# Four value tiles side by side in the first chunk, x in order on one queue, and the last FFN tile by halves

**Profiler page.** The page is one execution under the profiler, slowest core; times in us unless marked ns, Lnnn a source line. Parts: engine busy times, 40 slices in busy tenths (PEclk is TensorE's granted clock), DMA queues, the critical chain, the costliest instruction groups (busy, mean ns, idle before and its releaser), DMA issues.

```text
span 1264.7 us, 18811 instructions; the slowest of 8 cores (1260.0 to 1264.7 us)
## 1 busy us (share of the span) xinstructions
PE 1226.7 (97%) x5990; PEld 582.0 (46%) x5990; DVE 793.5 (63%) x1360; ACT 418.1 (33%) x579; POOL 318.2 (25%) x350
## 2 busy tenths in 40 slices
PE   3998999999999999999999999999999999999996
PEld 1443554554645544444444444444444444444442
DVE  4770397785876867843863674387357666665633
ACT  1330331422423324322322332231144344433442
POOL 3000403314123032032103102211324433443333
PEclk9999999999999999999999999999999999999998
DMA  8998513312224051243123203225963444434231
GB/s 179 194 172 147 168 33 82 119 34 86 82 59 134 9 118 50 84 101 125 42 51 110 99 10 100 92 77 82 202 176 130 136 128 120 139 129 120 87 129 67
DMA packets 95153, 132.86 MB, mean 105 GB/s; under 512 B 67520, under 2 KB 67520, under 8 KB 92240
## 3 DMA queue, kind: packets, MB, share of 16 engines
q1 hardware_dynamic: 91600, 107.54, 29.1%
q0 software_dynamic: 3168, 23.07, 10.9%
q10 hardware_dynamic: 288, 1.05, 0.3%
HBM read 96.48 MB, written 42.21 MB: 110 GB/s over the span
## 4 chain that ended last, share of the span: by engine, by line
PE 97%; DVE 1%; DMA 1%; issue 0%; another core or an unknown queue 0%; POOL 0%; ACT 0%; DVEq 0%; POOLq 0%; ACTq 0%
PE ps_s L506 35%; PE ps_o L553 34%; PE ps_v L630 9%; PE ps_k L600 9%; PE ps_r L615 9%; PE ps_e L553 1%; DMA xr<-xin 1%; DVE st L770 0%; DVE st L771 0%; PE ps_o L485 0%; POOL x1b L474 0%; ACT zb L726 0%; DVE zb L957 0%; ACT gT L693 0%
## 5 line engine op out<-in xcount | busy, mean ns | idle before, releaser
L506 PE MATMUL ps_s<-ln1T,K_sb 128*128 128x512 bf16 (+2 forms) x2304 | 446.4, 357 | 2.5 <-ACT gT L693 1.4
L553 PE MATMUL ps_o<-V_sb,gT 128*128 128x512 bf16 x1984 | 433.1, 379 | 4.5 <-DMA V_sb<-vv 3.4
L506 PEld LDWEIGHTS ps_s<-ln1T,K_sb 128*128 128x128 bf16 x2304 | 225.8, 98 | 222.0 <-issue 5.6
L553 PEld LDWEIGHTS ps_o<-V_sb,gT 128*128 128x128 bf16 x1984 | 193.3, 98 | 236.7 <-issue 5.7
L693 ACT ACTIVATE gT<-ps_s 128x512 bf16<-128x512 f32 (+2 forms) x288 | 158.3, 550 | 280.0 <-PE ps_s L506 279.8
L861 DVE TENSOR_TENSOR tmp<-gT 128x512 f32<-128x512 bf16 (+2 forms) x279 | 188.4, 676 | 71.5 <-ACT gT L693 56.0
L869 DVE TENSOR_TENSOR acc<-acc,tmp 128x512 f32<-128x512 f32 (+2 forms) x279 | 177.0, 634 | 0.9
L393 POOL TENSOR_TENSOR st<-st,half 128x1 f32<-128x1 f32 x62 | 44.3, 715 | 429.4 <-DVE st L823 339.2
L630 PE MATMUL ps_v<-Wv_sb,kaT 128*128 128x512 bf16 x512 | 115.7, 379 | 0.0
L615 PE MATMUL ps_r<-Wr_sb,xrT 128*128 128x512 bf16 x512 | 115.7, 379 | 0.0
L600 PE MATMUL ps_k<-xkT,Wk_sb 128*128 128x512 bf16 x512 | 111.8, 379 | 0.0
(11 more groups left out here) (94 smaller groups left out, 691.2 us busy)
## 6 DMA issues: line engine op xcount, KB each, us to landing
x1s<-yb SPq DMA_DIRECT2D x32, 512.0 KB, 3.0
x1b<-x1s SPq DMA_DIRECT2D x32, 512.0 KB, 3.2
out<-x1b SPq DMA_DIRECT2D x32, 512.0 KB, 2.7
xr<-xin SPq DMA_DIRECT2D x31, 512.0 KB, 4.9
xa<-xin SPq DMA_DIRECT2D x27, 512.0 KB, 5.8
ln2d<-ln2b SPq DMA_DIRECT2D x33, 256.0 KB, 2.2
K_sb<-kT POOLq DMA_DIRECT2D x8, 1024.0 KB, 35.3
V_sb<-vv POOLq DMA_DIRECT2D x8, 1024.0 KB, 82.6
```

The source lines that it names most:

```text
L506: i = pe.matmul(ps_s[use % 3][:, 0:COLS[c]], K_sb[:, o + d * 512:o + d * 512 + 128], ln1T[:, d * 512:d * 512 + COLS[c]], start=(d == 0), s ...
L553: i = pe.matmul(bank[:, h * 512:(h + 1) * 512], gT[:, s * 512 + o:s * 512 + o + 128], V_sb[:, s * D + h * 512:s * D + (h + 1) * 512], star ...
```

**Starting point.**

| what | before |
|---|---|
| median of three runs | 1268.85 us |
| the profiled execution's own time | 1265.8 us |
| its span on the slowest core | 1264.7 us |
| TensorE (PE) busy | 1226.7 us, 97% |
| VectorE (DVE) busy | 793.5 us, 63% |
| ScalarE (ACT) busy | 418.1 us, 33% |
| GpSimd (POOL) busy | 318.2 us, 25% |
| TensorE's longest wait for V | 3.4 us, once |
| TensorE's waits for gelu in the score stages | 1.4 us in all |
| cores, shortest to longest span | 1260.0 to 1264.7 us |

**Task.**

```python
def attn(x, K, V):                      # K, V: 4096 x 1024
    g = gelu(x @ K.T)                   # exact gelu
    w = g / norm(g, axis=-1) * sqrt(4096)
    return w @ V

def ffn(x, W_r, W_k, W_v, mu_r, mu_k):  # 1024 x 1024 weights
    x_prev = shift rows down by one (zero row first)
    xr = mu_r * x + (1 - mu_r) * x_prev
    xk = mu_k * x + (1 - mu_k) * x_prev
    k_act = square(relu(xk @ W_k.T))
    return sigmoid(xr @ W_r.T) * (k_act @ W_v.T)

x = inputs                              # 4 x 8192 x 1024, float32
x = x + layernorm(attn(layernorm(x), K, V))
x = x + layernorm(ffn(layernorm(x), ...))
```

**Modification.** Four things are changed. The first chunk's four tiles go side by side, the second of them starting late because its bank is the one that the sums of squares use; the order of the other engines follows. The four first x tiles are all issued by SyncE, in order. The last FFN tile is computed, gated and finished in two halves of columns, with two stores. VectorE's halo sums stand at 5, 3 and 0 key blocks in the tiles of a chunk, instead of 5, 2 and 2.

```diff
 def halo_keys(c, w):
-    o = 9 * (c - HALO)
-    first, last = ((o, o + 5), (o + 5, o + 7), (o + 7, o + 9))[w]
-    return range(first, min(last, NSB))
+    o = 8 * (c - HALO)
+    return (range(o, o + 5), range(o + 5, o + 8), ())[w]
...
-            ps_e = ps(ectx, "ps_e", [128, 1024], F32)
-        SIDE = 3
+            ps_e = [ps(ectx, f"ps_e{i}", [128, 1024], F32) for i in range(2)]
...
         def attn_bank(n):
-            return (ps_o[1], ps_e)[n] if n < 2 else ps_o[n % 2]
+            return ps_e[n] if n < 2 else ps_o[n % 2]
...
 # SyncE (the two x loads taken off ScalarE's queue)
             sp.dma_start(out=xr[0], in_=xin[0:128, :]).then_inc(s_xr[0], 16)
+            sp.dma_start(out=xr[1], in_=xin[128:256, :]).then_inc(s_xr[1], 16)
             sp.dma_start(out=yb[0], in_=xin[256:384, :]).then_inc(s_x0[0], 16)
+            sp.dma_start(out=yb[1], in_=xin[384:512, :]).then_inc(s_x0[1], 16)
...
 # GpSimd
             for c in range(NCH):
+                if c == 1:
+                    attn_root(0, 2)
+                    residual(2)
+                    ln2_root(0, 1)
...
                     attn_root(0, 1)
                     residual(1)
                     ln2_root(0, 0)
-                    attn_root(0, 2)
-                    residual(2)
-                    ln2_root(0, 1)
                     continue
...
 # TensorE, first chunk's values
                     for j in range(6):
-                        for w in range(SIDE):
+                        for w in (0, 2, 3):
                             values(0, w, range(4 * j, 4 * j + 4))
-                    for w in range(SIDE):
+                        if j == 0:
+                            square_sums(0)
+                            continue
+                        if j == 1:
+                            pe.wait_ge(s_l2, 1)
+                            values(0, 1, range(4))
+                        values(0, 1, range(4 * j, 4 * j + 4))
+                    for w in range(4):
                         values(0, w, range(24, NSB))
-                    pe.wait_ge(s_yat, 1)
-                    values(0, 3, range(NSB))
                     continue
...
 # TensorE, last FFN tile: the 8 blocks of one column half, then of the other
+                    if u == 31:
+                        for h in range(2):
+                            for di in range(8):
+                                i = pe.matmul(ps_v[1][:, h * 512:(h + 1) * 512], ...)
+                            i.then_inc(p_v, 1)
+                        continue
...
 # ScalarE
+                    if c == 1 and s == 3:
+                        attn_rows(0, 2)
+                    if c == 1 and s == 6:
+                        ln2_rows(0, 1)
-                    if c > 0 and s == (5 if c == 1 else 4):
+                    if c > 0 and s == (7 if c == 1 else 4):
                         attn_rows(c - 1, TILES[c - 1] - 1)
-                    if c == 1 and s == 8:
+                    if c == 1 and s == 10:
                         ln2_rows(0, 2)
-                    if c > 0 and s == 13:
+                    if c > 0 and s == (20 if c == 1 else 13):
                         ln2_rows(c - 1, TILES[c - 1] - 1)
...
                     ln2_rows(0, 0)
-                    attn_rows(0, 2)
-                    ln2_rows(0, 1)
                     continue
...
-            ffn_rows(31)
+            act.wait_ge(s_yst, 32)
+            act.activation(out=zb[1][:, 0:512], in_=zb[1][:, 0:512], func=AF.Identity,
+                           bias=st[:, 21:22], scale=st[:, 20:21]).then_inc(s_z, 1)
+            act.wait_ge(s_last1, 1)
+            act.activation(out=x1b[3][:, 512:1024], in_=x1b[3][:, 512:1024], func=AF.Identity,
+                           bias=st[:, 21:22]).then_inc(s_last2, 1)
+            act.wait_ge(s_last2, 1)
+            act.dma_start(out=out[31 * 128:, 512:1024], in_=x1b[3][:, 512:1024])
...
 # VectorE
             for c in range(NCH):
+                if c == 1:
+                    attn_stats(0, 2)
+                    ln2_stats(0, 1)
                 if c > 0:
                     attn_stats(c - 1, TILES[c - 1] - 1)
                 if c == 1:
                     ln2_stats(0, 2)
-                    ln2_stats(0, 3)
...
                 if c == 0:
+                    l2_rows(0)
                     for i in range(N1[1]):
                         ln1_stats(1, i)
-                    l2_rows(0)
                     attn_stats(0, 0)
                     attn_stats(0, 1)
                     ln2_stats(0, 0)
-                    attn_stats(0, 2)
-                    ln2_stats(0, 1)
                     continue
...
-            gate(31)
+            for h in range(2):
+                cols = slice(h * 512, (h + 1) * 512)
+                dve.wait_ge(p_v, 32 + h)
+                stepped(dve.scalar_tensor_tensor(out=zb[1][:, cols], in0=tb[1][:, cols], ...))
+                stepped(dve.bn_stats(st[:, 6 * h:6 * h + 6], zb[1][:, cols]))
+            stepped(dve.bn_aggr(st[:, 12:14], st[:, 0:12]))
+            dve.tensor_scalar(...).then_inc(s_vy, 1)
+            dve.wait_ge(s_yst, 32)
+            dve.scalar_tensor_tensor(out=x1b[3][:, 512:1024], in0=zb[1][:, 512:1024],
+                                     scalar=st[:, 20:21], in1=x1b[3][:, 512:1024],
+                                     op0=ALU.mult, op1=ALU.add).then_inc(s_last1, 1)
+            dve.wait_ge(s_z, 32)
+            dve.tensor_tensor(out=x1b[3][:, 0:512], in0=x1b[3][:, 0:512], in1=zb[1][:, 0:512],
+                              op=ALU.add).then_inc(s_out, 1)
```

More of the change, by code:

```diff
@@ L124, in build_program @@
         s_y, s_yst = sem("gated"), sem("out_scale")
+        s_last1, s_last2, s_end = sem("last_scaled"), sem("last_rows"), sem("st_last")
         s_hg, s_hsum, s_hhl, s_hl2 = (sem("halo_g"), sem("halo_sum"), sem("halo_hilo"),
@@ L357, in sp_program @@
                     sp.wait_ge(s_out, u + 1)
-                    sp.dma_start(out=out[u * 128:(u + 1) * 128, :], in_=x1b[u % 4]
+                    cols = slice(0, D if u < 31 else 512)
+                    sp.dma_start(out=out[u * 128:(u + 1) * 128, cols], in_=x1b[u % 4][:, cols]
                                  ).then_inc(s_ost[u % 4], 16)
@@ L545, in values @@
                 for s in keys:
-                    if s == (8 if c == 0 else 28) and w == 0:
+                    if s == 28 and w == 0 and c > 0:
                         square_sums(c)
@@ L625, in pe_program @@
                         pe.wait_ge(s_y, u - 1)
+                    if u == 31:
+                        for h in range(2):
+                            for di in range(8):
+                                i = pe.matmul(ps_v[1][:, h * 512:(h + 1) * 512],
+                                              kaT[:, di, t * 128:(t + 1) * 128],
+                                              Wv_sb[:, di * D + h * 512:di * D + (h + 1) * 512],
+                                              start=(di == 0), stop=(di == 7))
+                            i.then_inc(p_v, 1)
+                        continue
                     for di in range(8):
@@ L677, in ln2_rows @@
                                bias=st[:, 21:22], scale=st[:, 20:21]).then_inc(s_n2, 1)
-            act.dma_start(out=xr[1], in_=xin[128:256, :]).then_inc(s_xr[1], 16)
-            act.dma_start(out=yb[1], in_=xin[384:512, :]).then_inc(s_x0[1], 16)
             act.wait_ge(s_ones, 1)
@@ L757, in act_program @@
                         ffn_rows(u - 1)
-            ffn_rows(31)
+            st = sto[1]
+            act.wait_ge(s_yst, 32)
[5 more added lines that the diff above has]
+            act.wait_ge(s_last2, 1)
+            act.dma_start(out=out[31 * 128:, 512:1024], in_=x1b[3][:, 512:1024]
+                          ).then_inc(s_end, 16)
+            act.wait_ge(s_end, 16)
         def dve_program():
@@ L988, in dve_program @@
                         add(c, s - 1)
-                    if c > 1 and s == 6:
+                    if c > 0 and s == 6:
                         ln2_stats(c - 1, TILES[c - 1] - 1)
@@ L1019, in dve_program @@
                         l2_rows(c)
-                        if c == HV:
-                            halo_hi_lo()
                     if c == NCH - 1 and w >= 1:
@@ L1028, in dve_program @@
                             halo_sum(s)
+                        if c == HV and w == 1:
+                            halo_hi_lo()
             for c in range(BCH):
@@ L1046, in dve_program @@
                             mix(c + 1, m)
-            gate(31)
+            st = sto[1]
+            dve.wait_ge(s_tanh, 32)
+            dve.wait_ge(s_out, 30)
+            for h in range(2):
+                cols = slice(h * 512, (h + 1) * 512)
+                dve.wait_ge(p_v, 32 + h)
+                stepped(dve.scalar_tensor_tensor(out=zb[1][:, cols], in0=tb[1][:, cols],
+                                                 scalar=1.0, in1=ps_v[1][:, cols],
+                                                 op0=ALU.add, op1=ALU.mult))
```

(7 more changed lines are left out.)

**Predicted.** TensorE, busy 97% of the span, was taken to bound the kernel; 5.2 + 2.0 + 3.7 - 1.0 = 9.9 us off 1268.85 gave 1259 us, range 1254 to 1266.

**Outcome.** Change in run time: -0.37%.

The changed kernel takes 1263.79 us, the median of five executions (1263.5 to 1265.3 for the four that are compared), against 1268.55 us for the kernel before. Executions of either kernel in which cores of a die ran far slower, at mean granted clocks (the share of TensorE's full clock that they were given) from 0.81 to 0.98, are left out of the comparisons (the fifth here, 1357.95 us, is one). The ratio is 0.9963 with a 95% interval of 0.995 to 0.9976: faster by 4.8 us, a little under half of the 9.9 us that were forecast, inside the forecast range.

The account below looks back on a forecast made before the run.

Parts of the forecast that it names:

- the value stage: First chunk's values: four tiles side by side take back 3.4 us of wait and 1.8 us of slow clock, 5.2 us.
- the drain: Second chunk's scores: draining the first two tiles' banks stalls TensorE over 10 us, clock falls, 1271 us; slower given 0.04.
- the new cost: Second chunk's scores: the first two tiles' banks must be drained before them, ScalarE reaches the first gelu late; 1 us lost.
- The start: Kernel start: x loads in order on one queue land the first tile near 6 us instead of 8.0; 2.0 us gained.
- The end: Behind the last matmul: half-width gating saves 1.4 us, half-width activation and addition 2.3 us; together 3.7 us.
- The halo sums: Chunk boundaries: none shows a wait that these sums could cause, so nothing gained.

**Why the prediction was right in its parts and too high in the first result.**

The main cause of the measured gain of 4.8 us instead of 9.9 is a loss of TensorE clock on one die, for which the forecast sum had no term. In the executions of the result the four cores of die 1 were granted 0.989 to 0.993 of their clock on the mean (kernel before, in its profiled execution: 0.995 to 0.997), in stretches at 0.81, and the first chunk's scores took 61.7 us on the slowest core instead of 57.3. Run again in two later sets, the unedited kernel took 1259.3 and 1259.1 us with 0.996 to 0.999 on all cores, 9.0 and 8.1 us less than the kernel before beside it, against the 1259 that were forecast. On the slowest cores the traces with and without the loss took 1262.4 and 1258.2 us.

So the first step of the prediction that failed is the clock: it looked for a low clock only behind waits of TensorE, in the value stage and behind the drain, and put a change of it at nothing everywhere else, without a reason. In the result that was 4.2 us net, most of it in the first chunk's scores, where TensorE waited for nothing. That the loss does not come with every execution of the changed kernel is shown: seven later ones lacked it. What caused it in the first ones is not, and no clock of the kernel before is on record beside them, so it is not excluded that the change had a part in it. The second step that failed is a size, the new cost below.

- The value stage: four tiles side by side were to give back 3.4 us of wait for the last block of V and 1.8 us of low clock, 5.2 us. It went from 60.7 to 55.5 us. With the old value stage put back alone the kernel was 4.9 us slower: that stage took 64.4 us, and the scores of the next two chunks were 0.8 and 3.1 us shorter.
- The start: 2.0 us were put down for the x loads in order. The first tile was there at 5.4 instead of 8.0 us, the scores began 1.9 us sooner, and with the x loads back on two queues the changed kernel took 2.2 us more. On the kernel before, the loads in order alone moved nothing that could be measured (ratio 0.998 to 1.006): the wait for V, 5.2 us instead of 3.2 on the mean of the cores, took it back. The prediction added the terms as if they were independent; the start pays only because the value stage no longer waits.
- The end: 3.7 us were put down, 3.4 came (11.3 to 7.9 us behind the last matmul).
- The halo sums: forecast as nothing. With the old 5, 2 and 2 key blocks put back in the changed kernel the time moved by 0.6 us, within the uncertainty.
- The new cost is the mis-sized term: 1 us for the late drain of the first two banks. At the second chunk's scores it was 0.8 us (a wait of 0.59 for the first gelu), as reasoned. But 2.8 us more came one chunk later, in the third chunk's scores (43.2 to 46.0 us), where the prediction did not look: TensorE waited 2.56 us for the first gelu instead of 1.42, and ran at a granted clock of 0.57 for 4 us behind it. With the old value stage put back the wait was 1.15 us and these scores took 42.9 us. The gelu stands behind VectorE's moments of the second chunk's second tile, and the new value order makes these 1.4 us later. (The new halo sums make them another 1.4 us later, but take 1.6 us off GpSimd's root behind them.) So the cost was 3.6 us, not 1.

Sum on the slowest cores of the two traces without the loss: -1.9 for the start, +0.4 in the first scores, -5.2, +0.8, +2.8, -3.4, hence 1264.7 to 1258.2 us. That is 6.5 us, less than the 8 to 9 us between the medians: the trace of before was one of its shorter executions (1265.8 us by its own time). Its wait for V is not constant: its cores had between 1.5 and 5.2 us of it. So the agreement of the repeats with 1259 is partly luck: the new cost was taken 2.6 us too low, and what the kernel before loses at V was read from one core of one of its shorter executions. How much more it loses there in a median one, no trace shows.

**What to carry to other kernels.**

When a many-core kernel gains less than its stages show, compare the granted clock and the same stage's length on each die first, and run the same program again before explaining the difference by the code. A start made earlier is worth nothing while a transfer that does not move is awaited behind it; remove that wait first, then both gains add. Work that is pushed out of one stage onto an engine with slack can be paid where that engine is next waited for, here one chunk and about 80 us later, so follow its backlog to the next place where TensorE depends on it.

**What the runs showed of the hardware.**

- One die was granted 0.81 of TensorE's clock in common stretches of some microseconds, and 1.00 between them, while two cores of the other die ran the same matmuls at 1.00; seven later executions of the same program ran without it.
- A wait of TensorE of 2.56 us was followed by a granted clock of 0.57 over 4 us on one core, one of 2.59 us by 1.00 on another core of the same execution, and one of 1.42 us in the kernel before by 1.00.
- GpSimd's two small root steps took 1.51 and 0.95 us beside VectorE's halo sums, which read and write large tiles in SBUF, and 0.56 and 0.28 us without them.
- With two issuing engines the first of four 512 KB loads landed at 6.7 to 8.7 us on the eight cores, with all four in order on one at 4.6 to 5.8 us.
